# Layer 1 of a graph network: an address load on VectorE moved behind the first mask, and 342 tiles found by TensorE instead of 322

### Which function is being tuned?

```python
h = jnp.maximum(_layernorm(x, axis=-1), 0.0)
# layer 1, N_NODES = 12500, E = 200000
x_, y = h[src], h[dst]
c = w_comp[etype]                                   # 16 numbers for each edge
msg = jnp.einsum("eb,ebo->eo", c, jnp.einsum("ei,bio->ebo", x_, weight))
x_hat = x_ @ A1_w.T + A1_b
y_hat = y @ A2_w.T + A2_b + rel_emb[etype]
a = jnp.tanh(jax.nn.relu(jnp.sum(x_hat * y_hat, axis=-1) / sqrt(32)))
nei = jax.ops.segment_sum(a[:, None] * msg, dst, num_segments=N_NODES)
curr = h[src[last_e]] @ self_loop_weight            # last edge of each node
x = x + relu(where(in_deg > 0, nei + curr, 0))
```

### What does the change do?

In layer 1 the pattern of found tiles after the eighth group becomes 3, 2, 3 in place of 3, 2, so that 342 tiles are found by TensorE and 1,221 gathered by GpSimd (before: 322 and 1,241). In both layers the address of the addition is loaded behind the first mask of the step, ahead of the first pick, and no longer as the first part of `add`.

```diff
-NP = [[3] * FULL, [2 if s < 8 else 3 if s == FULL - 1 else 3 - s % 2 for s in range(FULL)]]
+NP = [[3] * FULL, [2 if s < 8 or s % 3 == 1 else 3 for s in range(FULL)]]
...
-                def add(g):
-                    base = dve.value_load(bases[0:1, n, bass.ds(g.s, 1)], min_val=0, max_val=NPAD)
+                def window_of(g):
+
+                    return dve.value_load(bases[0:1, n, bass.ds(g.s, 1)], min_val=0, max_val=NPAD) if g else None
+
+                def add(g, base):
...
                         if i < min(len(tiles), 2):
                             block_rows(new, tiles[i])
+                        if i == 0:
+                            base = window_of(back)
                         if i < len(left):
                             pick_rows(old, left[i])
                         if i == 0 and back:
-                            add(back)
+                            add(back, base)
```

### What does the profiler show before the change?

How to read it: one execution, slowest core, us unless ns; L and a number is a source line. 1 busy time by engine, 2 the same in 40 slices (tenths; PEclk the granted TensorE clock), 3 DMA queues, 4 the chain that set the end, 5 groups by cost and what they waited for, 6 DMA issues and landing times.

```text
span 3113.2 us, 107001 instructions
## 1 busy us (share of the span) xinstructions
PE 2980.0 (96%) x41366; PEld 2648.0 (85%) x41366; DVE 2628.6 (84%) x3885; ACT 1085.0 (35%) x2563; POOL 2298.0 (74%) x2421
## 2 busy tenths in 40 slices
PE   3999999999999999999799999999999999999998
PEld 3999999999999999999688888888788888888886
DVE  8777777878777777777689999899898999999986
ACT  2111111111111111111455555455455545555553
POOL 6777777777777777777477777777777777777774
PEclk9999999999999999999699999999999999999998
DMA  4111111111111111111233333333333333333332
GB/s 125 29 29 29 29 29 29 29 29 29 29 29 29 29 29 29 29 29 28 76 64 61 62 61 57 60 59 61 56 62 57 61 60 59 61 58 61 60 57 46
DMA packets 215841, 148.42 MB, mean 48 GB/s; under 512 B 120887, under 2 KB 196966, under 8 KB 215272
## 3 DMA queue, kind: packets, MB, share of 16 engines
q1 hardware_dynamic: 137992, 100.77, 13.4%
q0 software_dynamic: 77312, 40.51, 13.1%
HBM read 134.44 MB, written 8.22 MB: 46 GB/s over the span
## 4 chain that ended last, share of the span: by engine, by line
POOL 34%; issue 12%; PE 5%; DVE 1%; ACT 0%; DMA 0%; POOLq 0%; DVEq 0%; ACTq 0%
POOL xg L563 34%; PE ps L639 2%; PE ps L602 1%; PE ps L724 1%; PE ps L652 0%; PE ps L678 0%; DVE room L1103 0%; DMA xg<-h_table,idx 0%; PE ps L706 0%; PE ps L622 0%; DVE room L1018 0%; DVE row_var L977 0%; DVE room L1016 0%; DVE p_left L1014 0%; DVE blocks L1032 0%
## 5 line engine op out<-in xcount | busy, mean ns | idle before, releaser
L563 POOL DMA_INDIRECT xg<-h_table,idx x2414 | 2286.0, 947 | 779.5 <-issue 722.0
L639 PE MATMUL ps<-h,blocks 128*128 128x448 f32 x9968 | 2150.6, 372 | 67.5 <-DVE blocks L1032 62.5
L639 PEld LDWEIGHTS ps<-h,blocks 128*128 128x128 f32 x9968 | 1843.6, 189 | 276.4 <-issue 62.2
L1032 DVE TENSOR_TENSOR blocks<-scratch,ps 128x896 fp32r<-128x896 int16 x712 | 768.6, 1080 | 19.5 <-issue 13.9
L1103 DVE TENSOR_TENSOR room<-coef,ps 128x702 f32<-128x702 f32 (+1 forms) x522 | 606.7, 1204 | 5.2 <-issue 0.4
L907 ACT ACTIVATE p_left<-ps 78x128 f32<-78x128 f32 (+2 forms) x262 | 64.4, 246 | 1375.7 <-PE ps L665 1046.2
L1041 DVE SCALAR_TENSOR_TENSOR scratch<-ramp_sb,scratch,ps 128x448 f32<-128x448 f32 x712 | 481.3, 676 | 24.4 <-PE ps L639 16.0
L1046 DVE TENSOR_REDUCE xg<-scratch 128x32 f32<-128x448 f32 x712 | 441.6, 620 | 25.9
L724 PE MATMUL ps<-room,xg 128*32 128x52 f32 (+2 forms) x21882 | 391.3, 209 | 11.1 <-issue 5.7
L724 PEld LDWEIGHTS ps<-room,xg 128*32 128x32 f32 x21882 | 345.1, 109 | 29.6 <-issue 12.0
L1114 DVE TENSOR_TENSOR aggT<-aggT,ps 64x128 f32 (+1 forms) x262 | 74.1, 283 | 316.7 <-PE ps L703 268.1
(11 more groups left out here) (110 smaller groups left out, 1106.7 us busy)
## 6 DMA issues: line engine op xcount, KB each, us to landing
xg<-h_table,idx POOLq DMA_INDIRECT x2414
rows_b<-typ_short SPq DMA_DIRECT2D x130, 258.0 KB
scratch<-q_short SPq DMA_DIRECT2D x260, 96.0 KB
rows_b<-dst_short SPq DMA_DIRECT2D x130, 126.0 KB
coef<-in_edge_dram SPq DMA_DIRECT2D x130, 54.0 KB
att_tab<-p_table SPq DMA_DIRECT2D x393, 8.1 KB
p_table<-room SPq DMA_DIRECT2D x8, 297.0 KB, 3.7
X<-in_x_dram SPq DMA_DIRECT2D x7, 224.0 KB, 4.8
```

Of the source, the lines that this page charges most:

```text
L563: pool.indirect_dma_start(xg[:, g.q, t - g.s * J, :], None, h_table[n], bass.IndirectOffsetOnAxis(ap=idx[:, t:t + 1], axis=0)).then_inc(L. ...
L639: last = pe.matmul(found_ps[b], blocks[:, b, c, :], h_2[:, a, c], start=(c == 0 and a == 0), stop=(c == NCH - 1 and a == 1))
L1032: dve.tensor_tensor(blocks[:, b], q_b[:, g.b, i, :].unsqueeze(1).broadcast_to([P, NCH, P]), block_ps.unsqueeze(2).broadcast_to([P, NCH, P] ...
```

### How long did it take before?

| | before |
|---|---|
| time, median of 3 runs (lowest to highest) | 3119.96 us (3119.22 to 3120.47) |
| the profiled execution's own time, and its span | 3115.03 us, 3113.2 us |
| busy, share of the span: PE, DVE, ACT, POOL | 96%, 84%, 35%, 74% |
| one mask of a tile, DVE L1032, mean | 1080 ns |
| one pick, DVE L1041 and L1046, means | 676 ns and 620 ns |
| spreading, DVE L1103, mean of one half (both layers) | 1204 ns |
| chain that ended last: POOL, issue, PE | 34%, 12%, 5% of the span |

### What happened to the run time?

About level: a run takes 0.35% less time than it did.

| | before | after |
|---|---|---|
| time, median of the six undisturbed runs and five | 3119.95 us | 3108.98 us |
| the profiled execution's own time, and its span | 3115.03 us, 3113.2 us | 3108.92 us, 3107.0 us |
| ratio of after to before, 95% interval | | 0.9965 [0.9951, 0.9979] |

The change makes the kernel faster by 0.35%, about 11 us. A sixth run after the change, at 4110.04 us with a mean granted clock of 0.655, is left out as disturbed. The profiled pair differs by 6.1 us, less than the medians, because the profiled execution of before was itself 5 us under its median. The changed kernel was not run again there, so its gain can be put no closer than at 5 to 11 us; the traces account for 6 of them, and no run shows where the other 5 come from.

A forecast was written before the change was run, and what follows sets the result against it. The prediction took GpSimd to bound layer 1 before the change and TensorE after it. TensorE's 11.89 us a step against 11.87 us, over 122 steps, gave +2 us, about 3122 us, with a range of 3107 to 3141 us.

The forecast's parts named there:

- GpSimd sets the pace before: Layer 1 before the change: 9.5 gathers at 1.25 us each make a step of 11.87 us; VectorE and TensorE wait.
- The bottleneck passes to TensorE: Layer 1 after the change: TensorE at 11.89 us a step exceeds GpSimd's 11.66 us, and TensorE's waits nearly vanish.
- TensorE's new pace of 11.89 us a step: Layer 1, new pattern: three steps cost TensorE 9.97 + 2 x 12.85 = 35.67 us, 11.89 us each.
- A term of +0.02 us a step: Layer 1: TensorE's forecast 11.89 us a step against 11.87 us before, taken over 122 steps.
- the sum of +2 us: Whole kernel: (11.89 - 11.87) x 122 steps gives +2 us, about 3122 us.
- gaps that close in the steps with two tiles: TensorE's steps with two found tiles in layer 1: small gaps could close and take some 10 us off.
- The gain is less than GpSimd gave up: Layer 1: 20 gathers fewer take 25 us from GpSimd, yet the kernel's time was to stay, at +2 us.
- VectorE stays below the pace: VectorE in layer 1, busy 183.6 of 200 us: hiding 0.30 us of issue pays for most of the 20 more tiles.
- Waits for the third mask, the way to a slower end: TensorE in layer 1: waiting 0.4 us for the third mask in each of 81 steps would give about 3153 us.

### Why the time fell when no change was forecast

**The main cause.** Before the change GpSimd's gathers, one for each tile of 128 edges, set the pace of layer 1 alone. The change takes 20 of them, 25 us of GpSimd, to engines that waited for it (a found tile costs VectorE masks and a pick, and TensorE 14 matmuls with the masks), and at the same time the earlier address load takes 0.3 us a step from VectorE, which would have been the next to bind. Neither part pays alone: with the address load moved and the old pattern the ratio was 1.0002 [0.9992, 1.0012], with the new pattern and the load left at the addition 1.0048 [1.0031, 1.0065], and with both 0.9965 [0.9951, 0.9979]. With both, TensorE sets the pace, at 11.75 us a step in the loop against 11.81 us before. By the medians the kernel gained 11 us, and by the profiled pair 6; the other 5 are a difference between two sets of runs of the kernel before itself (3119.95 and 3114.29 us), whose cause no run shows.

**GpSimd sets the pace before, right.** From 1690 to 2960 us the chain that ended last was gathers and their issue alone (75.7% and 24.3%). One matmul of 14 taken from every found tile of the kernel before left its time at a ratio of 0.9999 [0.9990, 1.0009]. The Trainium skill, Perfetto Trace Analysis, Identifying the Most-Contended Engine, takes the engine of highest occupancy as the one to work on, and says that for TensorE the share of busy matmuls is no good measure of how close it is to its peak. The trace agrees with the second: TensorE was busy for 97% of the time and did not bind. It disagrees with the first: GpSimd, busy for 151.23 of 200 us, bound, and VectorE, busy for 183.57, did not; there the measurement decides. The 0.30 us between two gathers are not counted as busy, and yet no gather came closer: they started 1.25 us apart.

**The bottleneck passes to TensorE, right.** Its busy time in the window from 2000 to 2200 us went from 194.07 to 199.60 us, its waits for masks in 1400 us from 33.2 to 2.9 us, and one matmul less for each found tile took the changed kernel from 3108.98 us to 3095.27 us in a later set of runs, from a ratio of 0.9965 to one of 0.9936.

**TensorE's new pace of 11.89 us a step, wrong; this is the step that failed.** The prediction read 9.97 us for a step with two found tiles and 12.85 us for one with three, the latter as the 13.89 us from one row to the next less a printed wait of 1.04 us. Both were too long. After the change three steps in a row, two with three tiles and one with two, took 12.73, 12.58 and 9.74 us, 35.05 us instead of the forecast 35.67 us: 11.68 us a step instead of 11.89, and 11.75 us on average in the loop. What was left out is that products that follow one another overlap in the profile, and that a wait takes this overlap away. Three more lines of the kernel before show it:

```profile
2339.82 1.08 DVE L1032 TENSOR_TENSOR blocks<-scratch,ps 128x896 fp32r<-128x896 int16 x1
...
2339.88 1.00 PE L724 MATMUL ps<-room,xg 128*32 128x52 f32 x54
...
2344.77 3.10 PE L639 MATMUL ps<-h,blocks 128*128 128x448 f32 x14
```

The product that starts at 2344.77 us is printed to 2347.87 us, and the printed wait of 1.04 us begins there. From its start to the next product, at 2348.92 us, are 4.15 us; after the change two products without a wait between them took 5.87 us from the first to what follows them (2312.51 to 2318.38), 2.94 us each. So the wait cost 1.21 us and not 1.04, and 12.68 us are left of 13.89. The 9.97 us end in a wait too short to be printed: the mask came at 2340.90 us, TensorE's products before it were printed to 2340.88 us, and it went on at 2340.95 us, while after the change this product starts ahead of the printed end of the one before it, by some 0.07 us. Between starts of the same line where nothing waits (L690), the step with two tiles took 9.80 us on average before the change already, and the shortest with three 12.65 us. The Trainium skill, Perfetto Trace Analysis, Summary: the profiler window per engine type, says that a matmul's end in a profile is an estimate. The trace agrees: the next product starts 2.95 us after the start of a run that is printed as 3.10 us long (2337.75 and 2340.70).

A term of +0.02 us a step thus was one of about -0.07 us in the loop (7.4 us in 108 steps), and the sum of +2 us a fall of 11 us by the medians. The forecast did name gaps that close in the steps with two tiles and take some 10 us off, with a chance of 0.24 for any gain over 0.2%. Its price of these steps was indeed some 0.2 us too high, but the steps themselves hardly changed (9.80 to 9.77 us); the steps with three tiles fell from 13.83 to 12.73 us. That the time came out inside the stated range of 3107 to 3141 us is owed to the width of the range: with the measured 11.75 in place of 11.89 us, the same sum, (11.75 - 11.87) x 122, would give -15 us, as the step of before was also taken too long: 11.87 us, where the loop took 11.81.

**The gain is less than GpSimd gave up, right in kind.** Of the 25 us that 20 gathers cost, 11 us came out by the medians and 6 by the profiled pair. GpSimd's last gather ended 21 us earlier (3056.8 against 3078.0 us), and the kernel then ran on for 50 us instead of 35. TensorE's pace takes back the rest: the first ten steps with the new pattern, in which four and no longer three have three found tiles, took 3.5 us more than before, while GpSimd still had its lead from the start of the layer (before, they took 10.7 us each, less than the gathers of a step).

**VectorE stays below the pace, right only with both parts.** It was read from 183.6 us busy of 200. With the new pattern of found tiles and the address load at its old place VectorE waited for other engines in 3.7 of 1400 us, at 185 to 187 us busy of 200, and the loop took 11.95 us a step. With both parts the margin is about 0.1 us a step and not the 0.5 us or more that idle time suggested: with one matmul less for each found tile, VectorE took over the pace at 11.67 us.

**Waits for the third mask, the way to a slower end, did not come.** The forecast feared 0.4 us of waiting in each step with three found tiles, as VectorE makes the third mask late. TensorE waited for masks ahead of its products 6 times in 1400 us, 2.9 us in all, where 0.4 us in each of 81 steps would have been 32 us.

### What carries over to other kernels?

Where three engines stand within 2% of each other, as here (11.75 us a step for TensorE, 11.67 for VectorE, 9.33 gathers of 1.25 us for GpSimd), a small saving on one of them can be worth nothing until the others give way too; test the parts of such a change alone and together before keeping or dropping either. Price a step of TensorE from starts of the same line in stretches where nothing waits, not from a longer stretch less its printed wait. And don't read spare time off a busy share: GpSimd was at its limit at 76% busy and VectorE, with the new pattern alone, at 93%.

### What did the runs show of the hardware that was not expected?

In the hardware loop an address load just ahead of the addition left 0.31 us of idle time on VectorE (0.20 us in the steps behind the loop), though the reduction ahead of it ran for 0.62 us; behind a mask of 1.08 us, ahead of the pick, it left none (34.6 us of issue in 1400 us before, 1.7 us after).

The turn of the hardware loop cost VectorE about 1.1 us each time with the pattern alone (7.8 us in 7 times). It is time in which the engine waits for nothing that the profile shows. With VectorE setting the pace it came out in full: the seven steps with it took 13.90 to 14.13 us between starts on TensorE, in place of some 12.7.
